# Another opening order and 112 warm-up products between the steps of an attention kernel on eight cores

**Trace summary.** The page is one execution under the profiler, slowest core; times in us unless marked ns, Lnnn a source line. Parts: engine busy times, 40 slices in busy tenths (PEclk is TensorE's granted clock), DMA queues, the critical chain, the costliest instruction groups (busy, mean ns, idle before and its releaser), DMA issues.

```text
span 224.1 us, 3901 instructions; the slowest of 8 cores (220.3 to 224.1 us)
## 1 busy us (share of the span) xinstructions
PE 195.9 (87%) x1560; PEld 135.2 (60%) x1561; DVE 154.2 (69%) x273; ACT 101.5 (45%) x161; POOL 72.3 (32%) x104
## 2 busy tenths in 40 slices
PE   8669558949969999888999998999788998999994
PEld 3225324525449899665866656677354554789993
DVE  7498967994894216787998877568997977641001
ACT  0756249845653624121325555640227767361210
POOL 4757453780575856342000114102100005040000
PEclk9988889995999999999999999999999999999999
DMA  4761250530271421052160500052321003100011
GB/s 115 237 184 60 82 178 18 190 108 3 73 263 31 173 81 50 0 203 81 45 239 6 167 10 3 3 185 105 140 99 48 3 7 110 80 0 3 0 47 47
DMA packets 7457, 19.47 MB, mean 87 GB/s; under 512 B 1164, under 2 KB 1564, under 8 KB 7088
## 3 DMA queue, kind: packets, MB, share of 16 engines
q0 software_dynamic: 2512, 10.69, 14.4%
q1 hardware_dynamic: 4632, 8.26, 10.5%
q10 hardware_dynamic: 296, 0.28, 0.4%
HBM read 12.02 MB, written 0.52 MB: 56 GB/s over the span
## 4 chain that ended last, share of the span: by engine, by line
PE 56%; DVE 29%; ACT 4%; issue 3%; POOL 3%; DMA 2%; SPq 1%; DVEq 0%; ACTq 0%; POOLq 0%
PE one_ps L1203 13%; PE one_ps L1357 9%; DVE m_tok L1088 9%; PE pair_ps L1397 7%; PE one_ps L1415 6%; PE pair_ps L1392 5%; PE one_ps L1339 5%; PE one_ps L1294 3%; PE one_ps L1209 3%; DVE hx L1190 3%; DVE nm_tok L1110 3%; DVE normal_t L1131 2%; ACT probs L978 2%; DVE pv_t L1120 2%; PE pair_ps L1209 1%
## 5 line engine op out<-in xcount | busy, mean ns | idle before, releaser
L1088 DVE TENSOR_REDUCE m_tok<-pair_ps 128x4 f32<-128x1024 f32 x48 | 56.8, 1214 | 6.8 <-PE pair_ps L1397 6.7
L978 ACT ACTIVATE probs<-pair_ps 128x1024 f32<-128x1024 f32 x48 | 47.1, 1020 | 28.2 <-PE pair_ps L1397 26.0
L1357 PE MATMUL one_ps<-ff_w,hid 128*128 128x256 f32 x128 | 29.4, 379 | 0.0
L1146 DVE TENSOR_TENSOR y<-one_ps,res 128x512 f32<-128x512 f32 x10 | 6.9, 691 | 31.2 <-PE one_ps L1357 23.7
L1203 PE MATMUL one_ps<-hT,ff_w 128*128 128x256 f32 x192 | 26.4, 292 | 1.2 <-DVE hT L1068 1.2
L1397 PE MATMUL pair_ps<-k_stack,q_stack 64*128 64x256 f32 x192 | 24.1, 338 | 3.4 <-DVE k_stack L1019 2.2
L1203 PEld LDWEIGHTS one_ps<-hT,ff_w 128*128 128x128 f32 x192 | 24.2, 189 | 2.7 <-issue 2.3
L1357 PEld LDWEIGHTS one_ps<-ff_w,hid 128*128 128x128 f32 x128 | 23.6, 190 | 2.9
L962 ACT ACTIVATE hid<-one_ps,col 128x256 f32<-128x256 f32 x32 | 13.4, 470 | 26.2 <-PE one_ps L1203 26.2
L1415 PE MATMUL one_ps<-probs,v_ones 128*32 128x256 f32 x384 | 25.0, 388 | 0.0
L1397 PEld LDWEIGHTS pair_ps<-k_stack,q_stack 64*128 64x128 f32 x192 | 15.9, 191 | 13.5 <-issue 5.4
(11 more groups left out here) (115 smaller groups left out, 294.3 us busy)
## 6 DMA issues: line engine op xcount, KB each, us to landing
q_stack<-qT SPq DMA_DIRECT2D x12, 256.0 KB, 2.5
ff_w<-in_ff POOLq DMA_DIRECT2D x4, 512.0 KB, 5.4
ff_w<-in_ff POOLq DMA_DIRECT2D x2, 1024.0 KB, 7.6
ff_w<-in_qkv POOLq DMA_DIRECT2D x2, 768.0 KB, 5.0
k_stack<-kT SPq DMA_DIRECT2D x6, 256.0 KB, 2.5
k_stack<-ctxT SPq DMA_DIRECT2D x6, 256.0 KB, 2.5
row<-in_rows POOLq DMA_DIRECT2D x2, 512.0 KB, 4.0
probs<-in_ctxT POOLq DMA_DIRECT2D x3, 256.0 KB, 4.7
```

The lines of the kernel that those rows point to most:

```text
L978: nc.scalar.activation(probs[:, UNIT["probs", key], kt].rearrange("p n s -> p (n s)"), pair_ps[:, UNIT["pair", step]].rearrange("p h k s - ...
L1088: nc.vector.tensor_reduce(found, pair_ps[:, UNIT["pair", step]], AX.X, ALU.max).then_inc(taken(step).sem, 1)
L1357: mm = nc.tensor.matmul(d[:, t], hid[:, k, P * t:P * t + P], ff2_w[:, l, k], start=(k == t == 0), stop=(k == NF - 1), skip_group_check=True)
```

**Starting point.**

| | us |
|---|---|
| median of three runs | 226.27 (225.74 to 227.33) |
| profiled execution: time | 226.29 |
| profiled execution: span of the slowest core | 224.1 (cores 220.3 to 224.1) |
| mean granted TensorE clock, by core | 0.962 to 0.977 |

**Reference program.**

```
# L0: queries from x, keys and values from ctx, 16x16 weights per head
scores = einsum('bqhd,bkhd->bhqk', x_heads @ wq, ctx_heads @ wk)
scores = where(mask0 == 0, -1e20, scores)
attn   = softmax(scores / sqrt(256))
x = layernorm(out @ w_out + b_out + x, g1, beta1)        # out = attn @ (ctx_heads @ wv)
x = layernorm(relu(x @ w_ff1 + b_ff1) @ w_ff2 + b_ff2 + x, g2, beta2)
# L1
h = layernorm(x, ln1);  x = x + mha(h, h, h, mask1)      # self attention
h = layernorm(x, ln2);  x = x + mha(h, ctx, ctx)         # cross attention
h = layernorm(x, ln3);  return x + relu(h @ ff_w1 + ff_b1) @ ff_w2 + ff_b2
```

**Change tried.** Warm-up share and counts change (7 and 5 in the opening become 7 and 3; between the steps 56 become 112). The mask rows move out of the scheduled steps into the opening, ahead of `q0_w`, and the clearing of lane 1's raw buffer behind it. The third of each three raw loads goes to ScalarE's queue, followed by one exponential of a single column of zeros. Some costs, start times and landing times of the plan change, and all ranks and load times in `BONUS` are replaced, so that the order on every engine may change.

```diff
-WARM_US, WARM_SHARE, WARM_MOST, WARM_FIRST, WARM_NEXT = 0.22, 0.6, 40, 7, 5
+WARM_US, WARM_SHARE, WARM_MOST, WARM_FIRST, WARM_NEXT = 0.22, 0.85, 40, 7, 3
...
-FREE_AT = {"tensor": 5.2, "vector": 3.6, "scalar": 3.2, "gpsimd": 4.2, "sync": 4.0}
-LANDS = {("vector", ("mk", 0, 0)): 3.4, **{("tensor", ("qp", 0, 0, c)): 5.6 for c in range(PAIRS)},
-         **{("scalar", ("kt", 0, 0, c)): 7.2 if c else 5.0 for c in range(PAIRS)}}
+FREE_AT = {"tensor": 5.4, "vector": 7.0, "scalar": 4.6, "gpsimd": 4.8, "sync": 4.6}
+LANDS = {**{("tensor", ("qp", 0, 0, c)): 5.4 for c in range(PAIRS)},
+         **{("scalar", ("kt", 0, 0, c)): 8.2 if c else 6.8 for c in range(PAIRS)}}
...
-BONUS = {('window', 'tensor'): 0.1, ...
+BONUS = {('window', 'tensor'): 0.1, ...
...
# SyncE: raw ctx of lane 0
+        def raw_pairs(r, first, last):
+            dst = k_raw[r::PARTS, 0, 2 * first:2 * last].rearrange("p (c n) t -> p c (n t)", n=2)
+            return dst, dram["ctxT"][0].rearrange("(i c) t -> i c t", c=PAIRS)[:, first:last]
...
                 sp.wait_ge(raw_cleared, 1)
-                raw_pairs(0, 0, 1, "kraw0_first")
+                for r in (0, 1):
+                    sp.dma_start(*raw_pairs(r, 0, 1)).then_inc(landed["kraw0_first"], 16)
                 sp.wait_ge(raw_cleared, 2)
-                raw_pairs(0, 1, PAIRS, "kraw0")
+                for r in (0, 1):
+                    sp.dma_start(*raw_pairs(r, 1, PAIRS)).then_inc(landed["kraw0"], 16)
...
# ScalarE, after its three loads
+                act.wait_ge(raw_cleared, 1)
+                act.dma_start(*raw_pairs(2, 0, 1)).then_inc(landed["kraw0_first"], 16)
+                act.wait_ge(raw_cleared, 2)
+                act.dma_start(*raw_pairs(2, 1, PAIRS)).then_inc(landed["kraw0"], 16)
+
+                act.wait_ge(warm_ready, 1)
+                nc.scalar.activation(probs[:, 0, 0, 0, 0:1], warm_in[:, 0, 0:1], ACT.Exp)
                 act.wait_ge(landed["cols"], 16)
...
# VectorE
-                nc.vector.memset(k_raw[:, 1], 0.0).then_inc(raw_cleared, 1)
                 dve.wait_ge(landed["consts"], 16)
                 nc.vector.tensor_reduce(less[:], ...
+                dve.wait_ge(landed["mask0"], 16)
+                nc.vector.tensor_scalar(rows[:, 0:LANES].rearrange("p s k -> p (s k)"), mask0_raw, 0.0, L0_MASKED,
+                                        ALU.is_equal, ALU.mult).then_inc(rows_ready, 1)
+                nc.vector.tensor_scalar(rows[:, ZEROS], mask0_raw[:, 0:S], 0.0, None, ALU.mult).then_inc(rows_ready, 1)
                 dve.wait_ge(heads_product, 1)
                 ...
+                nc.vector.memset(k_raw[:, 1], 0.0).then_inc(raw_cleared, 1)
```

More of the change, by code:

```diff
@@ L88 @@
     ("vector", "ls"): 1.06, ("vector", "z"): 0.66, ("vector", "lz"): 0.86, ("vector", "ln"): 1.2, ("vector", "hl"): 1.4,
-    ("vector", "m1"): 2.4, ("vector", "mk"): 0.8, ("vector", "turn"): 0.13,
+    ("vector", "m1"): 3.4, ("vector", "turn"): 0.13,
     ("scalar", "ct"): 0.58, ("scalar", "q"): 0.82, ("scalar", "k"): 0.82, ("scalar", "nm"): 0.34,
@@ new lines @@
+BONUS = {('window', 'tensor'): 0.1, ('window', 'vector'): 0, ('window', 'scalar'): 0, ('window', 'gpsimd'): 0, ('window', 'sync'): 0.6, ('at', 'ctx0'): 26.9, ('at', 'ctx1'): 21.5, ('at', 'x0'): 16.8, ('at', 'x1'): 44.3, ('at', 'w_out'): 4.2, ('at', 'mask1'): 33.4, ('at', 'sides'): 28.2, ('at', 'xT1'): 0.6, ('at', 'ctxT0'): 38.9, ('at', 'ctxT1'): 47, ('at', 'rows1'): 65.7, ('at', 'rows2'): 91.2, ('at', 'ff1_00'): 28.4, ('at', 'ff1_01'): 8.6, ('at', 'ff1_10'): 132.4, ('at', 'ff1_11'): 14.4, ('at', 'ff2_0'): 49.7, ('at', 'qkv1'): 56.2, ('at', 'wo'): 56.8, 'rank': [-1273.9, -1625.7, -582.3, -2108.8, -1770.9, -46.4, 112.7, -1925, 160.6, -599.1, -1944.5, -1090.4, 725.3, 208.6, 130.5, -1839.8, 678.4, -631.7, 792.2, -299.6, 709.6, -1628, 373.4, -2947.8, -1968.3, -1598.8, -1036.4, -2823.1, 409.9, -998.8, -293.2, -1089.2, -1379.6, -928, -2121, -1596.2, -2284.5, -649.9, -563.2, -952.1, -1421.3, -920.4, -82.1, -575.8, -4110.4, 306.5, 537.2, -783.2, -1897.3, 430.7, -1151.8, -677.6, -700.3, -759.8, 1044.1, 2130.4, 1507.5, -111.1, -1464.3, 135.7, -2144.6, 620.7, -2066.5, 554.2, -2808.6, -1555.9, -2735.9, -712.9, -995.6, -1425.4, -252.4, -2352.7, -901.9, 1450.9, -911.6, -778.7, -853.8, 457.9, -945.1, -1757.9, -1943.7, -2093.7, 268.6, -342.2, -676.8, -1171.8, -1423.6, 212.1, 170.4, 303.6, -301.9, -1059.9, -2042.4, 958.6, -1821.5, -1166.8, -706.1, 155.8, 362.2, -807.1, -2225.8, -429.5, 917.9, -1340.5, -1230.7, -1051.4, 632.8, -475.8, -937.6, -32.3, -1604.1, -824, -10.5, -722.3, -356.1, 173.6, -872.9, -2277.3, 320.5, 1151.5, -81.3, -1095.8, -109.8, 94.1, -1026.8, -381.5, 581.4, -288.3, -387.7, -148.2, -686.6, -1314.2, 777.1, -508.2, -1706.7, 341.1, 159.9, -1119, -1268.8, -215.4, 2067.4, -831.3, -117, -1790.9, -1529.9, -383.3, -1422.5, -302.7, -1698.4, 365.5, -990.1, -841.5, -1985.8, 622, 542.5, 431, 635, 614.7, 682.5, 1092.9, 215.1, -1486.1, 1737.8, -250.8, -126.8, 193.6, 73.9, -1911, -783.1, -756.3, -634.5, -440.6, -1190.1, -167.9, -1003.5, 735.6, -2205, 34.9, -1216.4, -465.2, -699.1, -2018.4, 446.2, 27.3, -2032.6, -516.8, -1030.3, -1029.3, 407.4, -784.8, -560.9, -183.2, -1316.8, -1621.3, -1344.5, 361.1, -1937.3, 1297.4, 1671.6, -2028.7, -1325.3, -850.7, -647.2, 421, -1839.8, 369.3, -2128.7, 235.3, -598.1, -708.9, -33.1, 973.3, 359, 281.2, -1499.9, -533.5, -365.8, -1289.2, 71.7, -1740.7, 925.9, -573.1, -241.8, -657.8, -1006, 781, 558, -333.7, -430.4, -1507.3, -811.2, -1719.6, -1574.9, 1183.9, -418.7, -1911.7, -1247.9, -686.7, -650.9, 161, -833.5, -51.9, -1346.3, -285.2, -34.1, -1813.3, 978.9, -590.9, 34.5, 191.5, -1265.8, 209.5, 291.9, -1375.1, -1456.8, -349.6, 542.8, -1087.8, 1098.3, -659.1, -990.2, 132.5, 323, -382, 1120.9, -1228.3, 1230.1, -88, -2099.9, 730.3, 304.2, -321.2, -1326.2, -1425.8, -1086.4, -841.6, -141, 351.1, 719.5, -494.6, -3163.5, -1392.7, 878.2, 796.8, -1301.7, -1816.2, -861.2, -2001.5, -1167.5, -1055.8, -161.6, 909.7, -636, -1712.3, 730, -668, -683.3, 139.7, -1035.4, 589.3, 576.3, -211.2, 2130.3, 566.7, 306.7, -361.7, -132.6, -2038.3, -739.9, -498.5, 356, -560.2, -1183.8, 414.3, -993.1, 29.7, -269.6, -598.4, -2042.3, -660.1, -991, -1559.6, -959.4, -1899.5, -2336.2, 754.7, -1495.7, -1133.7, -351.3, -1435.4, -1444.3, -927.2, 225.5, -435.3, -1038.6, -308.8, 43.2, -144.8, 202.1, -925.6, 3984.5, 464.5, -847.8, -361.4, -1215.9, -957.9, 1880.7, 921.9, -293, 474.9, 3267.3, -174.5, -579.8, -1758.6, -426.4, 266.7, 255.1, -59.2, -64.5, -736.4, -1303.5, 294.1, -581.3, 21.5, -346.6, -956.9, -1067.4, 1538, -2030, -957.1, 1245.1, -147.9, -930.4, -345.1, 482.4, 173.2, -2884.3, -896.9, -582.7, -2402.7, -552.5, -309.9, -690.5, -316, 149.7, -2655.8, 746.7, 233, 1020.5, -2895.3, -558.6, -2331.1, 91.7, -1797.8, -212, -1473.3, 1221.7, -152.9, 871.6, -531.3, 823, -485.6, -853.8, -1620.6, -1940.3, 130.6, 46.8, -2255.7, -1365.8, -2046.6, 664.7, 634.2, -956.8, -2612.1, 167.6, -791.7, 3.2, 778.6, 22.1, -2328.5, -1476.5, 192.5, -512.4, -303.9, -477, 478.9, -197.7, 727.3, 38.7, -554.7, -1002.9, 429.2, -1287.6, -488.6, 45.8, -2288, 462.8, -1002.5, -856.3, -1423.6, -58.1, -1493.2, 228.9, -306.7, -1247.7, 945.2, 541.3, -2027.8, -331.7, -1510.3, -2159.9, 1649.5, -1248.8, 644.8, -887.6, 2487.3, 51.4, -118, 746.1, -92.2, 430.1, -544.7, -600.1, 914.9, 342.8, -1474.4, -113.2, 703.3, -51.5, -835.1, 839.7, -1346.2, 1122.7, -412.2, -121, -1780, 1480.9, -1055.1, 453.5, -281.4, -465.8, -1801.4, 1410.5, 706.7, 293.2, -1013.3, -736.5, -25.8, -1224.1, -1151.6, -2557.4, -710.8, -807.3, 954.6, 177.3, -1127, -1132, -621.8, -264.4, -1159.1, -898.3, -296.7, -321.8, 1038.7, 217, 369.5, -1047, -77.8, -1418, -738.4, -945.5, -139.4, 264.8, 763.3, -2696.6, 1044.5, -416.3, -1281.4, 1549.3, 292.2, -955, -1170.2, -1375.7, 1492.3, -216.3, -1012.6, -380.3, 407.7, -982.9, -33.4, -2180, -588.1, 1269.9, -976.6, 146.9, -1134.5, -186.1, -1003.7, -514.6, -1803.6, -1289.8, 1006.1, -3578, -71.4, -1691.4, 23.5, -503.4, 2265.6, -768.2, -1672.5, -1541.8, -160.7, -30.6, -1799.2, -1905.8, 681.2, -1751.6, -1202.8, 2421.4, -535.2, -1339.6, 1136.6, -1342.1, -1645, -510.3, -1403.1, 197, -1013.2, -2314.2, 132.2, -1239.5, -2399.3, -656.4, -2241, -404.2, -693.7, -860.5, -426, 481.6, -782.1, -1483.2, -765.3, -437.7, 1132.3, 627.5, 59.4, 880.8, 411, -1270.1, -880.4, -546.2, -1192.7, -941.2, -751.9, 191.9, 339.1, -1150.9]}
@@ L150, in plan @@
     for n, kb in LOAD_KB.items():
-        first = ([(G, EARLIER[n])] if n in EARLIER else []) + ([(V, ("mk", 0, 0))] if n == "mask1" else [])
+        first = ([(G, EARLIER[n])] if n in EARLIER else [])
         p.add(G, ("load", n, 0), "load", first, kb=kb, own=2 * COST[G, "load"] if n == "kraw1" else 0.0)
     dense(("fold", 0, 0), "fold", [(G, ("load", "w_out", 0))], [A])
-    p.add(V, ("m1", 0, 0), "m1", [(G, ("load", "mask1", 0)), (V, ("mk", 0, 0))])
+    p.add(V, ("m1", 0, 0), "m1", [(G, ("load", "mask1", 0))])
     dense(("m1", 1, 0), "m1", [(V, ("m1", 0, 0))], [A])
@@ L158, in plan @@
     dense(("turn", 0, 0), "turn", [(G, ("load", "sides", 0))], [V])
```

(9 more changed lines are left out.)

1 line of the change is left out of this document (removed), and 4 rows, old and new, of the table COST.

**Effect.** Slower: a run takes 4.0% more time than it did.

The kernel became slower: 235.65 us median (234.43 to 238.66) against 226.0 us (225.71 to 227.33) of the kernel before, a ratio of 1.0397 [1.0311, 1.0484], or 9.0 us (9.7 between the medians). The profiled execution took 234.43 us, its span on the slowest core is 232.3 us (cores 226.4 to 232.3). The mean granted TensorE clock of the cores is 0.971 to 0.993 instead of 0.962 to 0.977.

What follows compares the result with a forecast made beforehand. Up to about 60 us, a nearly always busy VectorE and TensorE's reduced clock were taken to bound the kernel. The sum was 226.3 - 1.5 (opening) - 4.5 (clock) + 2.7 (warm-ups) = 222.9 us, order zero, range 218.0 to 228.0 us.

Steps and rivals of the forecast that it cites:

- 1.5 us won in the opening: Opening: earlier table load (1.0 to 1.3 us), memset moved (about 0.5), mask rows earlier (about 1); overlapping, counted 1.5 us.
- 4.5 us won by a fuller clock: First 60 us: more warm-ups fill holes ahead of clock dips; at most 6.7 us back, 4.5 us counted.
- 2.7 us paid for warm-up products that push real ones back: TensorE: 56 more warm-up products take 13.6 us; a fifth, 2.7 us, counted as pushing real products back.
- The new order I count as zero: Order of steps on the engines: no gain or loss counted, with 3 us either way.
- 13.5 us: TensorE in 9 to 20, 20 to 30 and 50 to 60 us: reduced clock counted as 13.5 us at half speed.
- busy nearly all the time up to 60 us: VectorE up to about 60 us: busy nearly all the time, one of two bounds, with TensorE waiting for it.
- behind 60 us only the new order could change anything: Behind 60 us: the clock is full, so only the new order of the steps can change anything there.
- this mechanism: TensorE: warm-ups start when their bank is free, often by VectorE's row maxima; those outlasting the wait push real products back.
- its sentence on the other side: Half the new warm-ups on the path (6.8 us), clock gives 3 us: 228.6 us; slower by over 1%: chance 0.18.

**Why the prediction was wrong.**

It forecast 222.9 us, as a sum of four terms (they add up to 223.0): 1.5 us won in the opening, 4.5 us won by a fuller clock, 2.7 us paid for warm-up products that push real ones back, and nothing for the new order. The kernel took 235.65 us against 226.0, by the ratio 9.0 us longer.

The main cause is in two parts, each shown by a run. With the old warm-up setting put back, the changed kernel took 230.96 us (ratio 1.0214): 4.1 of the 9.0 us are the added warm-up products. The other 4.8 us remain with the new order of the steps and the opening; the new opening alone, on the old order, took 225.88 us, exactly as before, so they are the order's (with its load times), alone or together with the opening.

VectorE's ten residual sums serve as milestones, and show two places. The core that ends in the middle of the eight, 5.9 us later than before, loses in the last cross attention, from the sixth to the seventh sum: 31.4 us before, 38.2 after, 35.4 with the old warm-ups. The other 3.2 us are that the slowest core, which sets the time, ends 4.6 us above that one instead of 1.4; most of this is there at the first sum.

**"The new order I count as zero" failed.** It cost 4.8 us, more than the 3 us allowed either way. The diff replaces every rank of a list scheduler, and the traces of the new order with the old warm-ups show what it did in the last cross attention. TensorE does values and keys of lane 1 (the second of a core's two sequences), and VectorE the layer norm of lane 1, ahead of the first scores and row maxima of lane 0. So on core 0 lane 0's first scores start 3.3 us behind the sixth sum instead of 0.4, the negated maxima come 14.9 us behind it instead of 10.3, and the scores for the exponentials, which need them, 19.0 instead of 14.1. With the queries moved 2.8 us earlier it was no faster (233.53 us), and with the first maxima moved too it was worse than with neither move (235.94 us, negated maxima 17.9 us behind the sum). With the whole old order put back from the middle of the self attention on, and one weight load early as there, the 10.3 and 14.1 us returned, and from the fifth to the last sum the core took 82.9 us (82.8 before, 86.0 with the new order): that part of the price is shown to be the order's. The time fell to 229.77 us, 1.1 of the order's 2.1%, but most of this is the slowest core, which ended 2.6 instead of 4.1 us above the median one.

The prediction also left out that the slowest core counts: with the new order and the old warm-ups it ends 4.1 us above the median one, 1.4 before, and this is the larger part of the order's price (2.7 us, against 2.2 on the median core). It is made in the opening and the first attention: in the profiled execution the slowest core stood 4.2 us above the median at the first sum, with a granted clock of 0.78 and 0.73 in 9 to 20 and 20 to 30 us. In that kernel's executions the cores with a lower mean clock are the late ones (0.955: 228.4 to 229.3 us, 0.985 and above: 222.3 to 226.3); moving loads of the opening back made the cores even, 2.0 us, but the median one 1.5 us later. Whether the clock makes a core late or a wait makes both was not isolated, so the cause of this part stays open.

**The price of the warm-up products was mis-sized, and so was what the clock gives back.** The two together were counted as 1.8 us won. The new warm-ups on the old order cost 3.0 us (229.31 us, +1.3%), on the new order 4.1. The clock did rise, but less than on the core that was looked at. There 0.84, 0.83 and 0.67 (9 to 20, 20 to 30 and 50 to 60 us) became 1.00 in all three stretches; the mean of the eight cores went from 0.85, 0.93 and 0.74 to 0.85, 0.98 and 0.98. Counted as the prediction did, that is 10.0 us at half speed before and 4.1 after, where it had 13.5 us, so by the same counting 2.9 us, an estimate from these rows, is the most that these stretches gave back. By the Trainium skill, TensorE: Matmul & The Clock Gate, section "Why this matters for your kernels", gaps between bursts of products are what takes the speed away; the trace agrees in the first stretch, with TensorE busy 10.88 us at a clock of 1.00 against 7.67 at 0.84, while in the third it was busy 9.12 us with 64 products at 0.67 and 8.21 us with 80 at 1.00, so the busy time alone does not tell. VectorE, which was said to be busy nearly all the time up to 60 us, was busy 6.37 of the 10 us of this third stretch. And the time did not follow the clock: with the new warm-ups on the old order the first sum came 0.9 us earlier, and the fourth at 93.2 us against 93.0, so of the 4.5 us nothing was left at the fourth sum, the end of layer 0. Whether they were never there or were paid back at once by the products that lift the clock, no run separated.

The price, on the other hand, was paid mostly behind 140 us, where the clock had been full before and there was nothing to win. The prediction said that behind 60 us only the new order could change anything; with the new warm-ups on the old order the lag was 0.2 us at the fourth sum and 3.6 at the last. There VectorE's maxima and TensorE's scores take turns on three double banks: a maximum sets a bank free, warm-up products that wait for the same bank start first, and scores that are ready stand behind them (six products, 1.47 us, in one place). The share of warm-up products on the chain that ended last went from 4% to 8% of the span, about 9 us more. The prediction named this mechanism, and in its sentence on the other side, which puts half of the products on the path and gets 3 us back from the clock, it came to 228.6 us. A loss of 2.3 us is near the 3.0 that the warm-ups cost on the old order; the order's share was in neither sum.

**The opening's 1.5 us came to nothing.** The table load and the mask rows moved as described (3.63 instead of 7.25 us, 4.88 instead of 5.88 on the slowest core), but with the new opening alone 0.4 us were seen at the first eviction of keys, 0.4 us at the first sum, and the ratio was 0.999 [0.9968, 1.0011]. That both waits end well before the next shared one would explain it, but no run tested this.

A late weight load, which the chain of the kernel after showed with 3% of the span, was worth little on the median core: issued earlier, it gave 0.9 us there. The time fell to 232.55 us, mostly as the slowest core was nearer to the others, which differs from run to run at the first sum already.

**What to carry to other kernels.**

Put warm-up products only where the granted clock is low and the wait they fill is longer than they are; where the clock was full here, products that started when a bank came free delayed ready scores (1.4 us in one place). No run here tried warm-up products placed by that rule. A clock that rises is not yet time won, as the products that lift it take TensorE's time too: measure by the milestones of the engine that leads (here 0.9 us at the first sum, nothing at the fourth), and read the clock on all cores, not on one. A new order from a scheduler is a change of its own: price it by when each lane's first result gets its turn on every engine that it passes, and take the whole order of a stretch back when testing it; here single moves gained nothing. Where the slowest core sets the time, follow it and the median core apart: they lost in different places.

**What the runs showed of the hardware.**

Small VectorE instructions on data in SBUF can stand still while GpSimd works. The one that negates the maxima, 128x16, takes 0.17 us in the last attention; before, on core 0, it took 4.23 us at 45 us, through several instructions of GpSimd (this and the next are timelines of all engines):

```profile
45.25 4.23 DVE L1110 SCALAR_TENSOR_TENSOR nm_tok<-m_tok,nm_tok 128x16 f32<-128x16 f32 x1
45.59 1.42 POOL L846 TENSOR_TENSOR res<-y,row 128x256 f32<-128x256 f32 x2
46.97 2.48 POOL L799 TENSOR_TENSOR ff_w<-ff_w 128x512 fp32r<-128x512 f32 x2
```

and after, on core 4, its neighbour took 3.05 us:

```profile
39.85 3.74 POOL L798 TENSOR_TENSOR ff_w<-ff_w 128x512 fp32r<-128x512 f32 x3
40.57 3.05 DVE L1110 TENSOR_SCALAR nm_tok<-m_tok 128x16 fp32r<-128x16 f32 x1
```

Both end within 0.03 us of GpSimd's group. The Trainium skill, GPSIMD Engine Reference, section "Specifications", says that GpSimd shares its SBUF interfaces with VectorE, with contention for instructions with two SBUF inputs or in a two-port mode; the trace agrees for the first of the two, which has two such inputs, with 4.23 against 0.17 us. The second has one, and the trace does not show its mode. In the chain of before such waits are most of `DVE nm_tok L1110 3%` of the span; no run here removed them.
